# A transformer layer on eight cores: the score bounds' matmuls go to another PSUM bank

### What is the reference?

```python
def attn(x, ...):                       # x: (4, 2048, 2048), 16 heads of 128
    q, k, v = proj(q_w), proj(k_w), proj(v_w)
    scores = einsum('bhqd,bhkd->bhqk', q, k) / sqrt(128)
    scores = where(causal, scores, -1e30)
    av = einsum('bhqk,bhkd->bhqd', softmax(scores), v)
    gate = sigmoid(einsum('bhqd,ed->bhqe', q, gate_w) + gate_b)
    return einsum('bsd,ed->bse', (av * gate).transpose..., o_w)

def ffn(x, ...):                        # 5632 hidden, ternary weights with scales
    return (silu(x @ gate_w.T * gate_s) * (x @ up_w.T * up_s)) @ down_w.T * down_s

x = x + layernorm(attn(layernorm(x)))
x = x + layernorm(ffn(layernorm(x)))
```

### What was edited?

The matmul of a bound writes bank 5 and no longer takes a turn of the ring. In attention the ring of banks 6 and 7 is then left to the projections alone; before attention the other turns shift as well.

```diff
     def gen_sum(self, h, a, n):
 
         q = self.q
-        b = self.next_bank()
+        b = 5
         out = self.bank(b, n * 128)
         t = self.mm(out, self.k["cneg"][:, :],
                     self.absq[:, 128 * a:128 * (a + n)], True, True,
                     [self.tok["absq", h]] + self.bf[b], tok=True)
```

### What did one profiled run look like?

One profiled execution on the slowest core, in us unless ns is written; L12 is line 12 of the kernel. 1 busy time (PEld: TensorE's weight loads), 2 busy tenths in 40 slices (PEclk: granted clock), 3 DMA queues, 4 the chain that ended last, 5 costly groups with the idle time before them and its releaser, 6 DMA issues.

```text
span 1804.0 us, 30338 instructions; the slowest of 8 cores (1792.2 to 1804.0 us)
## 1 busy us (share of the span) xinstructions
PE 1676.2 (93%) x12133; PEld 1148.7 (64%) x12192; DVE 565.9 (31%) x1263; ACT 714.2 (40%) x819; POOL 6.7 (0%) x16
## 2 busy tenths in 40 slices
PE   2789999999998899999999999999999999999993
PEld 2466666666665444566666666666666688888882
DVE  3345555555555566411111111111111011111145
ACT  4446546545556332443333333333333322222223
POOL 0000000000000000000000000000000000000000
PEclk9899999999999899999999999999999999999997
DMA  7423333323333353543344443343342534334457
GB/s 261 142 76 134 117 118 118 118 94 117 141 112 129 146 199 140 195 175 126 135 140 140 141 139 122 137 139 126 133 140 94 181 123 147 139 132 144 133 173 260
DMA packets 43747, 256.01 MB, mean 142 GB/s; under 512 B 4880, under 2 KB 5920, under 8 KB 19536
## 3 DMA queue, kind: packets, MB, share of 16 engines
q1 hardware_dynamic: 42192, 244.34, 39.2%
q0 software_dynamic: 1408, 9.65, 1.3%
HBM read 235.09 MB, written 18.87 MB: 141 GB/s over the span
## 4 chain that ended last, share of the span: by engine, by line
PE 89%; DVE 5%; ACT 3%; issue 2%; DMA 0%; DVEq 0%; POOLq 0%; POOL 0%; ACTq 0%
PE psum L388 87%; PE psum L393 1%; DVE a_V L526 1%; DVE a_yb L1120 1%; ACT a_h1b L436 1%; ACT a_yb L1114 1%; DVE psum L621 1%; DMA gwf<-gwt_d 0%; ACT a_wb L289 0%; DVE a_Bb L558 0%; DVE st L413 0%; DVE a_gat L678 0%; ACT mv L399 0%; DVE std L1103 0%; DVE a_yb L1125 0%
## 5 line engine op out<-in xcount | busy, mean ns | idle before, releaser
L388 PE MATMUL psum<-a_h2T,a_fw 128*128 128x384 bf16 x4128 | 671.3, 326 | 0.0
L388 PEld LDWEIGHTS psum<-a_h2T,a_fw 128*128 128x128 bf16 x4128 | 403.9, 98 | 266.8
L388 PE MATMUL psum<-a_wd,a_hdn 128*128 128x256 bf16 x3168 | 346.2, 273 | 0.7 <-DVE a_hdn L958 0.7
L388 PEld LDWEIGHTS psum<-a_wd,a_hdn 128*128 128x128 bf16 x3168 | 309.9, 98 | 36.9 <-issue 1.0
L388 PE MATMUL psum<-a_h1T,a_wb 128*128 128x384 bf16 x1536 | 294.8, 331 | 21.2 <-ACT a_wb L289 7.0
L958 DVE SCALAR_TENSOR_TENSOR a_hdn<-psum,cf,a_sg 128x384 bf16<-128x384 f32 x132 | 81.3, 616 | 596.0 <-PE psum L388 568.9
L949 ACT ACTIVATE a_sg<-psum,cf 128x384 bf16<-128x384 f32 x132 | 76.5, 581 | 435.4 <-PE psum L388 435.4
L388 PEld LDWEIGHTS psum<-a_h1T,a_wb 128*128 128x128 bf16 x1536 | 147.5, 99 | 111.0 <-issue 29.1
L625 ACT ACTIVATE a_P<-psum 128x512 bf16<-128x512 f32 x192 | 109.3, 572 | 192.3 <-DVE psum L621 177.9
L388 PE MATMUL psum<-a_wb,a_h1T 128*128 128x256 bf16 x1152 | 153.9, 276 | 26.9 <-DVE a_V L526 20.3
L289 ACT CAST a_wd<-a_sth 128x1024 bf16<-128x1024 f32 x88 | 91.2, 1044 | 219.4 <-PE psum L388 153.2
(11 more groups left out here) (75 smaller groups left out, 816.4 us busy)
## 6 DMA issues: line engine op xcount, KB each, us to landing
a_sth<-wd_d SPq DMA_DIRECT2D x88, 512.0 KB, 4.7
a_stg<-wg_d SPq DMA_DIRECT2D x23, 1024.0 KB, 5.3
a_stg<-wu_d SPq DMA_DIRECT2D x23, 1024.0 KB, 5.2
a_stx<-wg_d SPq DMA_DIRECT2D x21, 1024.0 KB, 5.2
a_stx<-wu_d SPq DMA_DIRECT2D x21, 1024.0 KB, 5.3
a_stg<-wv_d SPq DMA_DIRECT2D x16, 1024.0 KB, 5.3
a_stg<-wk_d SPq DMA_DIRECT2D x16, 1024.0 KB, 5.1
a_stg<-wq_d SPq DMA_DIRECT2D x16, 1024.0 KB, 4.8
```

Of the source, the lines that this page charges most:

```text
L388: return self.q.do("T", lambda e: e.matmul(out, lhsT, rhs, start=start, stop=stop, skip_group_check=True), waits, tok)
```

### How fast was the old version?

| what | before |
|---|---|
| time, median of 3 (lowest to highest) | 1805.01 us (1804.53 to 1805.19) |
| the profiled execution's own time, its span | 1805.51 us, 1804.0 us |
| even cores 0, 2, 4, 6: spans | 1801.6, 1799.8, 1800.4, 1804.0 us |
| odd cores 1, 3, 5, 7: spans | 1793.1, 1792.2, 1794.2, 1796.3 us |
| busy share: TensorE, VectorE, ScalarE | 93%, 31%, 40% |
| mean granted clock of TensorE, core 6 | 0.981 |
| 340 to 420 us: TensorE, VectorE, ScalarE busy | 75.31, 43.10, 46.30 of 80 us |

### Did it help?

Run time went down by 0.93%.

The changed kernel takes 1788.22 us, median of four executions (1787.73 to 1788.34). The ratio to the kernel before is 0.9907, with a 95% interval of 0.989 to 0.9924: 17 us less.

The account below looks back on a forecast made before the run. The prediction took TensorE, almost without a gap in attention, to set the time. Of 27 us of V-copy waits, 10 and 2 us return at bank 5, leaving 15 to 17 us off: 1789 us, range 1782 to 1799.

Parts of the forecast that it names:

- nearly all of the 27 us of V waits go: TensorE's attention-stage waits for VectorE's V copies on core 6, 27.2 us in 32 waits, were expected to go almost entirely.
- bank 5 costs 10 to 12 us: New waits at shared bank 5: about 10 us in seven pairs of heads, about 2 us more at three-bound rows.
- 1.5 us for a pair of heads: Waits at shared bank 5 in attention, counted per pair of heads; in seven pairs about 10 us.
- 2 us for the bounds outside the pairs: Three bounds in a row before head 0 and for head 15 each wait for one copy, about 2 us more.
- few tenths that I set beside it for gate jobs: In bank 5, a gate job soon after the last bound may wait some tenths of a us.
- 27 - 10 - 2 = 15 to 17 us: Net gain: V waits removed, less bank 5 waits in seven pairs, less those before head 0 and for head 15.
- the forecast of 16 us less: The whole kernel's predicted saving, given as 15 to 17 us off, with 1789 us predicted.
- odd cores gain less and end just below: Odd-numbered cores, 17.7 us of V waits on core 7, gain less but ended 8 us earlier, so follow just below.
- jobs collide at nearly every bound, 1812 us: Strongest counter-case: bank 5 jobs collide at nearly all 48 bounds, 0.7 us each before and behind, 1812 us; slower's chance 0.04.

### Why was the prediction right?

**The main cause.** The score bounds stood between the V projections in a ring of two PSUM banks, so that a V projection (or what came behind it) waited for VectorE to copy the one before out of the same bank. On core 6 TensorE lost 29.6 us in 35 such waits. With the bounds in bank 5 none is left. Sharing bank 5 takes 11.8 us back: waits for the bounds' copies rose from 1.4 to 10.6 us, those for VectorE's gating operation, which reads the transposes in this bank, from 2.6 to 5.2. The sum with two smaller terms is 18.3 us less on core 6 and 17.3 us less in the mean of the four even cores; these became 18.0 us shorter in the mean (14.2 to 21.4), and the measured time fell from 1805.0 to 1788.2 us. The Trainium skill says in "Perfetto Trace Analysis", section "Matmuls", that independent matmul groups should rotate through different PSUM banks, so that one's evacuation overlaps the next one's matmuls; the rows here agree, with 29.6 us for a rotation that a small group had broken.

**The forecast "nearly all of the 27 us of V waits go".** Right; all went. I had read them from 150 to 610 us only; three more before that make 29.6 us. That the altered order of turns does not do it alone is shown by a kernel in which a bound takes no turn either but writes the ring's next bank: its V projections alternate over both banks too and never wait for a V copy, yet they wait for the bound's copy instead, and it took 1826.0 us. So the gain needs a bank outside the ring; that it needs the alternation too was not run, but follows from the code, since a bound that still took a turn would send each V projection back to the bank of the one before.

**The forecast "bank 5 costs 10 to 12 us".** Right in sum, 11.8 us, and partly by luck, since its errors cancel. I counted 1.5 us for a pair of heads and got 1.25 (0.18 + 0.26 + 0.81 us), and 2 us for the bounds outside the pairs and got 3. One step was mis-sized: I took the second of two adjacent bounds to wait for 0.55 us, the time of the copy alone, and called this no loss against the 0.52 us of before. It waits 0.81 us: the copy starts 0.10 us after the first bound's matmul has ended (225.27 to 225.37), takes 0.56 us, and the second matmul starts 0.15 us after it (225.93 to 226.08). The few tenths that I set beside it for gate jobs didn't come in the pairs; instead a transpose waits 0.18 us for a bound's copy, a direction that I had not counted. With the second bound of such a row sent back to the ring, core 6's waits fell by 6.6 us and its span by 7.2 us, to 1775.4 us. So the price of the shared bank is real time.

**The sum "27 - 10 - 2 = 15 to 17 us".** It gives 15 us; nothing in it leads to 17. With the 29.6 us of V waits of the whole span it gives 17.6, where the even cores got 18.0 in the mean. That the forecast of 16 us less lay so close to the 16.8 us measured is therefore in part luck.

**The forecast "odd cores gain less and end just below".** Wrong, without harm. I read their V waits up to 610 us and found 17.7 us, but their attention lasts to beyond 700 us. Over the whole span core 7 had 24.8 us in 28 waits. While V is projected their bounds never stand two in a row, so almost nothing comes in, and they got 22 to 28 us shorter, more than the even ones. Core 7's waits in all fell by some 21 us, and its span by 28.4. The other 7 us are busy time (1669.7 us before, 1662.1 after): a matmul that had to wait also runs without the overlap with the one in front of it, 0.17 us in the place on core 6 (1.37 us less for 1.20 us of idle time). For 28 waits that is about 5 us, by my estimate; the rest is not traced. It changed nothing, since the even cores stayed the slowest. But that they gained was needed: with the change on the even cores alone the kernel took 1798.0 us, set by the odd ones.

**The way to the other side, "jobs collide at nearly every bound, 1812 us".** It didn't come in the changed kernel, where a V projection of 2 us and more stands between most bounds, but it is near. With the same bank 5 and the bounds issued in a row, core 6 waited 34.0 us instead of 15.8 for that bank's readers, and the kernel took 1815 to 1820 us, slower than the one before.

**What stays open.** Bounds in bank 5 that still take a turn of the ring were not tried. The even cores, which run one program, differ by 4 us in their spans (1782.4 to 1786.2 us), and their granted clock in the stretch from 50 to 100 us differs too, 0.84 or 0.90. What decides which core gets the lower clock is not shown. Nor is it shown why bounds in a row made one even core, another in each execution, 10 to 16 us longer than the others. In the profiled execution the granted clock of this core fell to 0.50 behind the row of waits, five times, and that of the others, with the same waits, didn't.

### What carries over to other kernels?

In a ring of two PSUM banks, any small matmul that takes a turn puts the next long one back on a bank whose copy has just begun; look for waits of a copy's length or more behind it (here 0.5 to 1.2 us, for copies of 0.42 or 0.68 us), and find the small one a bank that long work doesn't use. Then look at who else uses that bank and how close together: a shared bank costs a copy plus hand-over (0.81 us here) only where two of its users come one behind the other. When judging a gain, read the waits of every kind of core over its whole stage, since the time is that of the slowest one after the change.

### What did the runs show of the hardware?

The wait for a bank is longer than the copy. The copy takes 0.55 us; from the start of one bound's matmul to that of the next in the same bank it is 1.13 us (224.95 to 226.08 in the kernel after), 0.32 us of it the matmul itself, 0.10 us until the copy starts and 0.15 us behind it.

A run of short waits can bring the clock down. In the kernel with the bounds in a row, TensorE was busy until 166.0 us and then idle for 0.48, 0.81 and 0.81 us with one short matmul after each; behind that the granted level fell from 2.4 to 1.2 GHz on core 2, with the third of these bounds at 168.8 us and until almost 172 us, while core 6 kept it behind the same three waits. Core 2 shows this five times between 160 and 320 us, each time behind three bounds in a row; the granted clock of cores 0, 4 and 6 stays at 1.00 there. From one such row to that of a pair of heads later it is 68.0 us on core 2 (168.78 to 236.81) and 64.8 on core 6 (165.92 to 230.74), so two falls cost 3.2 us, and five about 8 of the 10.6 us by which core 2 is longer (an estimate). The granted clock (third number from the right, behind TensorE's busy time) in 160 to 180 us, of core 2 and then of core 6:

```profile
160.00:180.00 20.00, 17.62 (x130) 0.91 0.29 106
```

```profile
160.00:180.00 20.00, 17.90 (x137) 1.00 0.30 106
```

The Trainium skill, "TensorE: Matmul & The Clock Gate", section "A second HAM failure mode: psum-queue depth-cycling", describes frequent micro-idles between matmul groups that make the clock swing between its two levels; the trace of core 2 agrees, with a mean granted clock of 0.977 where core 6 had 0.983. That of core 6, with the same idle times, shows no swing, so they don't always bring it.

Even with no such row of bounds the cores differ in this. Stretch, its length, TensorE busy, granted clock, DMA share and GB/s of 50 to 100 us, before attention, on cores 4 and 6 of the kernel before:

```profile
50.00:100.00 50.00, 39.84 (x304) 0.90 0.40 137
...
50.00:100.00 50.00, 39.84 (x283) 0.83 0.43 145
```

and on cores 4 and 6 of the kernel after:

```profile
50.00:100.00 50.00, 39.84 (x288) 0.84 0.43 141
...
50.00:100.00 50.00, 39.84 (x307) 0.90 0.42 144
```

Core 6 had the lower clock before and the higher after, core 4 the other way round. The first projection behind a wait of 5.03 us for a weight's cast (line 289) starts at 74.87 us before and at 71.56 after on core 6, 3.3 us earlier, and at 71.98 and 74.32 us on core 4, 2.3 us later. Core 6 gained 21.4 us, of which its waits account for 18.3, and core 4 gained 14.2 us, where its waits account for 16.4: the clock of this stretch gave to the one and took from the other.
